# Semaphore increments in the expert routing on VectorE: two operations keep them, the others lose them

### What does this kernel compute?

```python
gates = jnp.einsum('bsd,ed->bse', x, gate_w)
scores = jax.nn.sigmoid(gates.astype(jnp.float32))
sel_scores = scores + expert_bias
_, inds = jax.lax.top_k(sel_scores, K)                       # E = 16, K = 8
selected = jnp.take_along_axis(scores, inds, axis=-1)
selected = selected / selected.sum(axis=-1, keepdims=True)
selected = selected * ROUTE_SCALE
onehot = jax.nn.one_hot(inds, E, dtype=selected.dtype)
combine = jnp.einsum('bske,bsk->bse', onehot, selected)
...
y = jnp.einsum('bsed,bse->bsd', ye, combine).astype(x.dtype)
```

### What was edited?

`settled` keeps its wait and loses the increment. One increment is put ahead of the first `max` of each sequence and one behind the wait ahead of each `match_replace`.

```diff
             def settled(back=0):
                 dve.wait_ge(route_steps, route_count - back)
-                dve.sem_inc(passed, 1)
 
             def chained(ins):
                 stepped(ins)
@@
                         part = [slice(t * EXPERTS, (t + 1) * EXPERTS) for t in range(QT)]
                         top = [slice(t * TOP, (t + 1) * TOP) for t in range(QT)]
+                        dve.sem_inc(passed, 1)
                         for t in range(QT):
                             stepped(dve.max(best[:, s, top[t]], select[:, s, part[t]]))
                         for t in range(QT):
                             settled(QT - 1)
+                            dve.sem_inc(passed, 1)
                             stepped(dve.match_replace(left[:, s, part[t]], best[:, s, top[t]], select[:, s, part[t]], TAKEN))
                         settled()
```

### Where does the old version spend its time?

The page is one execution under the profiler, slowest core; times in us unless marked ns, Lnnn a source line. Parts: engine busy times, 40 slices in busy tenths (PEclk is TensorE's granted clock), DMA queues, the critical chain, the costliest instruction groups (busy, mean ns, idle before and its releaser), DMA issues.

```text
span 205.5 us, 5325 instructions; the slowest of 8 cores (203.7 to 205.5 us)
## 1 busy us (share of the span) xinstructions
PE 193.2 (94%) x1854; PEld 162.5 (79%) x1854; DVE 164.3 (80%) x581; ACT 145.1 (71%) x398; POOL 81.6 (40%) x110
## 2 busy tenths in 40 slices
PE   7998999997999989899998999999999999999990
PEld 6877887896678988667785867877665999999990
DVE  0469999878699769989999889898892597868863
ACT  2457676754797704899769899969999499756730
POOL 1179305582252160711001100734313656958741
PEclk9999999999999999999999999999999999999997
DMA  5597000999943944003000000170506700390000
GB/s 121 154 214 191 5 2 12 105 111 222 200 79 75 183 109 164 3 0 115 2 3 2 3 0 0 27 242 5 156 3 150 262 2 0 54 344 22 2 27 26
DMA packets 11515, 17.44 MB, mean 85 GB/s; under 512 B 1760, under 2 KB 8416, under 8 KB 11488
## 3 DMA queue, kind: packets, MB, share of 16 engines
q1 hardware_dynamic: 11200, 16.57, 34.4%
q10 hardware_dynamic: 288, 0.52, 1.2%
HBM read 16.27 MB, written 0.82 MB: 83 GB/s over the span
## 4 chain that ended last, share of the span: by engine, by line
PE 60%; DVE 21%; issue 7%; ACT 5%; POOL 4%; POOLq 0%; DVEq 0%; ACTq 0%
PE shared L733 6%; PE shared L598 5%; DVE e L1140 4%; PE outs L718 4%; PE outs L605 4%; PE shared L600 4%; PE shared L599 4%; PE turned L700 4%; DVE e L1152 4%; ACT e L1005 3%; PE scores L790 3%; PE scores L676 2%; PE outs L825 2%; PE turned L806 2%; POOL h_lo L1366 2%
## 5 line engine op out<-in xcount | busy, mean ns | idle before, releaser
L1005 ACT ACTIVATE e<-e,neg_max 128x256 f32<-128x256 f32 x64 | 31.7, 506 | 0.5 <-DVE neg_max L1140 0.5
L968 ACT ACTIVATE pT<-turned 128x512 f32<-128x512 f32 (+1 forms) x48 | 26.1, 594 | 5.2 <-PE turned L806 3.3
L1366 POOL TENSOR_TENSOR h_lo<-pT,h_hi 128x256 fp32r<-128x256 f32 x31 | 22.4, 737 | 8.3 <-ACT h_hi L1044 8.1
L1140 DVE CUSTOM_DVE_ANT_0 e<-scores,bias 128x256 f32<-128x256 f32 x64 | 23.3, 420 | 2.3 <-PE scores L790 2.0
L1152 DVE TENSOR_SCALAR e<-e,inv_sum 128x256 f32<-128x256 f32 x64 | 19.8, 352 | 1.1
L598 PE MATMUL shared<-xT_hi,w_hi 128*128 128x256 f32 x64 | 20.0, 312 | 0.6 <-DVE xT_lo L1094 0.3
L1346 POOL TENSOR_TENSOR rstd<-var_eps,minus_half 128x1 f32<-128x1 f32 (+1 forms) x12 | 7.1, 596 | 31.8 <-DVE var_eps L1175 31.5
L790 PE MATMUL scores<-kT,qT 64*128 64x256 f32 x128 | 18.2, 401 | 1.0 <-DVE neg_max L1140 1.0
L1341 POOL TENSOR_TENSOR experts_lo<-raw,experts_hi 128x384 fp32r<-128x384 f32 x9 | 9.0, 1027 | 24.4 <-ACT experts_hi L937 24.4
L1336 POOL TENSOR_TENSOR e<-e,inv_sum 128x320 f32<-128x320 f32 x16 | 11.1, 720 | 18.1 <-DVE inv_sum L1128 18.0
L599 PE MATMUL shared<-xT_lo,w_hi 128*128 128x256 f32 x64 | 18.0, 282 | 0.0
(11 more groups left out here) (216 smaller groups left out, 570.1 us busy)
## 6 DMA issues: line engine op xcount, KB each, us to landing
bias<-line_scratch SPq DMA_DIRECT2D x16, 192.0 KB, 6.7
raw<-in_w_qkv SPq DMA_DIRECT2D x10, 256.0 KB, 11.1
v<-comb_scratch SPq DMA_DIRECT2D x4, 512.0 KB, 6.7
qT<-comb_scratch SPq DMA_DIRECT2D x4, 512.0 KB, 9.2
raw<-in_experts SPq DMA_DIRECT2D x3, 576.0 KB, 3.8
raw<-in_experts SPq DMA_DIRECT2D x2, 768.0 KB, 4.7
w_out<-in_w_out SPq DMA_DIRECT2D x2, 512.0 KB, 4.5
raw<-in_w_qkv ACTq DMA_DIRECT2D x2, 256.0 KB, 5.2
```

The source lines that it names most:

```text
L968: act.activation(pT[0:rows, b, part], turned[0:rows, part], ACT.Copy).then_inc(ready.sem, 1)
L1005: ins = act.activation(part, part, ACT.Exp, bias=neg_max[:, b, c:c + 1], scale=-1.0, accum_out=prob_sum[:, b, c:c + 1])
L1140: dve.tensor_tensor_reduce(e[:, b, c * SEQ:(c + 1) * SEQ], scores[:, par, qt * SEQ:(qt + 1) * SEQ], bias[:, half * HALF + 2 * pair + par, ...
L1366: pool.tensor_tensor(h_lo[:, g % RING, :], h[:, g % 3 * SEQ:(g % 3 + 1) * SEQ], h_hi[:, g % RING, :].bitcast(F32), ALU.subtract).then_inc( ...
```

### What were the times without the change?

| | |
|---|---|
| time, median of 3 runs | 206.97 us (206.65 to 207.47) |
| the profiled execution's own time | 207.3 us |
| span of its slowest core | 205.5 us (cores 203.7 to 205.5) |
| TensorE matmul busy | 193.2 us, 94% of the span |
| VectorE busy | 164.3 us, 80% |
| ScalarE busy | 145.1 us, 71% |
| GpSimd busy | 81.6 us, 40% |
| the chain that ended last, by engine | TensorE 60%, VectorE 21%, issue 7%, ScalarE 5%, GpSimd 4% |

### Faster or slower?

The edit hardly moved the run time (-0.32%).

| | before | after |
|---|---|---|
| time, median of 20 runs each | 207.01 us | 206.38 us |
| ratio of the times | | 0.9968 (95%: 0.9953 to 0.9983) |
| span of the slowest profiled core | 205.5 us | 203.8 us |
| start of one_plus in the first routing, 8 cores | 136.9 to 138.8 us | 135.8 to 137.6 us |
| from there to the last instruction, 8 cores | 66.64 to 66.80 us | 66.13 to 66.29 us |

The account below looks back on a forecast made before the run. VectorE was taken to bound the first routing, TensorE the second. Four links at 0.12 us (0.48) less 0.12 ahead of max give 0.36 us, so 206.97 becomes 206.65 us (rounded), range 206.1 to 207.2.

Parts of the forecast that it names:

- The price of one increment: First routing, VectorE: gaps of 0.03, 0.02 and 0.09 us around an increment, so one costs about 0.12 us.
- an increment ahead of an operation with a second wait would save nothing: First sequence, ends of first and third routing step and ahead of parts: the wait then needs its own instruction.
- only four links count: First routing, links to the reciprocal, to select, to picked and to total: 4 x 0.12 = 0.48 us saved.
- such a wait costs more than the increment did: The other side: standing-alone waits at three places cost 0.15 us each, 0.45 together; time about 207.05 us; no separate chance given.
- those three links: First routing: select to xT_lo, total to qT, inv_total to parts; by the prediction these save nothing.
- The new increment ahead of max: First routing: the added increment gives back 0.12 us of the saving.
- the sum: First routing: four links save 0.48 us, the increment ahead of max gives back 0.12; net 0.36 us, about 0.2%.
- The second routing brings little: Second routing: five or six links go, some 0.6 us of VectorE, but TensorE paces it, so nearly no gain.
- The bound given: Second routing: TensorE loses at most 0.07 us at the transposes that need parts.

### Why was the prediction right, and where it was not?

**The direction and the place held; the size came near in part by luck.** It said that VectorE bounds the stretch of the first routing, that bare increments stand visibly between its small dependent operations, and that removing them is worth 0.36 us of the kernel, to 206.65 us. Measured were 206.38 against 207.01 us (ratio 0.9968, 0.9953 to 0.9983), and 0.51 us from the start of the routing to the end. The main cause is the seven increments of the first routing: with these alone put back the time from one_plus, the routing's first operation, to the end rose from 66.23 to 66.70 us, where the kernel before has 66.74. They let VectorE catch up 0.45 us that it lay behind TensorE: the bias addition after the routing started 8.22 us after one_plus before, 7.77 after.

**The price of one increment held.** The forecast was 0.12 us for each; six of seven gaps shrank by 0.11 to 0.12 us, from 0.15 to 0.03, and the seventh by 0.19. The increment and the wait ahead of it are one instruction of 0.02 us; the cost is that it begins only when the result is there, and that the next operation starts 0.09 us after it. The seventh gap, ahead of xT_lo, held a second such instruction, a wait, and so was 0.22 us. The Trainium skill, "Perfetto Trace Analysis", section "Per-engine timelines", draws the same difference: an instruction that the sequencer handles alone does its waiting in the sequencer, which fetches the next one only afterwards, whereas an operation of VectorE is pushed into a wait queue and the sequencer goes on. The gaps of 0.15 and 0.03 us agree.

**The step that failed: an increment ahead of an operation with a second wait would save nothing.** The prediction took it that the wait freed of its increment would need an instruction of its own, so that only four links count; it even held it possible that such a wait costs more than the increment did, 0.15 us each. With the increments put back on just those three links the time rose by 0.18 us: 0.23 us in the two gaps behind picked, less 0.05 us that had been idle without them. In the kernel after, the three gaps are 0.03 us each, where they were 0.22, 0.15 and 0.15. There is indeed an instruction of its own, but it is another wait that sits on it. Ahead of parts it is the one for the padding, at L1252 of the kernel after:

```profile
L1252 DVEq EVENT_SEMAPHORE  x1: 21/21/21, 143.7 to 143.7; - x1
```

It runs at 143.7 us, 1.4 us before parts (145.10), and parts itself carries the wait for the last result. The same holds ahead of xT_lo, where a wait for xT_hi and the PSUM bank runs at 138.2 us, while select runs (138.17 to 138.36), and ahead of qT. These other waits were long fulfilled and are passed while the operation ahead still runs, and so the number of waits cost nothing here.

**The new increment ahead of max was mis-sized.** Forecast 0.12 us, measured none: max started at the same time as the accumulator read ahead of it in both kernels (143.16 and 141.58 us). No wait for a VectorE result stands ahead of that increment: in the trace it is done at 140.73 us on core 5, while the bias additions run, 0.84 us before max starts. So an increment is not dear as such, only one that follows an unfulfilled wait.

**What the sum left out: how far the saving can reach.** Taken with all seven links VectorE saves 0.88 us, twice what arrived. First, picked, the operation that selects the scores of the chosen experts, took 0.37 us back: it has two inputs in SBUF and was held until a subtraction of GpSimd ended (it ended 0.05 us after it in both kernels), so starting sooner it waited longer, 1.05 instead of 0.69 us. With three of GpSimd's subtractions replaced by fills it took 0.19 us in both kernels. Second, TensorE's scores set a floor under the next bias addition, at 7.77 us after one_plus. With picked released VectorE met it in both kernels, and in the changed one sat idle 0.89 us for the scores. So even without GpSimd's hold no more than the 0.45 us could have come out of this stretch, and without that hold the increments of the first routing would have cost nothing. The forecast of 0.36 us came near the 0.45 because errors offset each other: 0.40 us too little for links not counted and 0.12 for a cost ahead of max that wasn't there, against 0.43 us lost behind the links in picked and ahead of the bias addition, which the sum did not have.

**The second routing brings little, as forecast.** The bound given was 0.07 us, TensorE's wait for parts. With the increments back there alone the sum over the experts of the first sequence ended 0.07 us later. Between the kernels before and after, both with GpSimd's fills, 0.05 us is left for it at that point and 0.04 at the end of the second sequence's sum. With the increments back in the second routing alone the kernel ended 0.35 us later, though; the other 0.28 us come from one multiplication that started after 0.46 us idle much further on, on all cores, and why is open.

**What stays open in the size.** The timed difference is 0.66 us with an interval of 0.35 to 0.97, which holds 0.51. A part of the rest may be a hold of 0.8 us that single cores suffered: a softmax division ahead of the routing's second half met the start of a GpSimd subtraction and took 1.21 instead of 0.35 us. It was seen in 3 of the 32 core executions whose increments ahead of xT_lo were all in place, where the subtraction began 0.03 to 0.07 us after the division, and in none of the 32 others, where it began at least 0.25 us after. That the kernel before suffers it and the kernel after does not is so far plausible; none of the 8 cores profiled before had it, and how much of the timed difference it makes is not shown.

### What carries over to other kernels?

Let the operation that needs a result carry the wait for it, and don't put a bare semaphore instruction between the two: here each such instruction behind an unfulfilled wait cost 0.12 to 0.19 us, and one with nothing to wait for cost nothing. Before adding up such savings, look at how far the engine lies behind the next thing it waits for; here 0.88 us were saved and 0.45 us was all that TensorE's scores left to gain. And look for operations whose duration differs at equal shape (picked 0.19, 0.69 and 1.05 us): here another engine held them, and what was saved ahead of them was lost in them.

### What did the runs show of the hardware beyond what was expected?

- An operation of VectorE with two SBUF inputs (32 elements a partition) is held while a GpSimd subtraction of two SBUF tensors runs, and ends 0.05 us after it: 0.69 or 1.05 us instead of 0.19. A GpSimd fill that overlapped its first 0.14 us didn't hold it (0.19 us). The Trainium skill, "SBUF — State Buffer", section "SBUF: two separate sides", states that the two engines share a port pair as an exclusive lock for the whole instruction, and that a VectorE operation with two SBUF inputs meets it only against a GpSimd operation that reads SBUF; these runs agree.
- The hold can fall on either side, and 0.01 us decide which. In all 64 core executions a division with a single SBUF input comes near the start of a GpSimd subtraction. Where GpSimd began 0.03 us after the division (3 of them) the division took 1.21 us instead of 0.35 and the subtraction 1.03; where it began 0.04 to 0.07 us after (29) the division took 0.35 and the subtraction 1.15 to 1.20; where it began 0.25 us or more after (32) neither was longer (0.35 and 1.02 to 1.03).
- An operation can be held for nearly all of another one: after, GpSimd's third subtraction started at 142.32 us and picked at 142.34, and picked waited for all of it.
